# Four fused convolution layers: whole groups on chip and 64x32 matmul tiles in the second layer, a 12-strip loop in the last, repacked mixing weights, an earlier cap

**Trace summary.** One profiled execution on the slowest core, in us unless ns is written; L12 is line 12 of the kernel. 1 busy time (PEld: TensorE's weight loads), 2 busy tenths in 40 slices (PEclk: granted clock), 3 DMA queues, 4 the chain that ended last, 5 costly groups with the idle time before them and its releaser, 6 DMA issues.

```text
span 18224.3 us, 724769 instructions
## 1 busy us (share of the span) xinstructions
PE 15579.3 (85%) x325666; PEld 9240.6 (51%) x325666; DVE 12099.3 (66%) x12977; ACT 8875.3 (49%) x10480; POOL 143.8 (1%) x156
## 2 busy tenths in 40 slices
PE   9887787787888877888888888888888888888988
PEld 9854333333333334555555555555555555555555
DVE  5577444444555555777777777777777777777777
ACT  1111111112777765555555555555555555555555
POOL 0011000000000000000000000000000000000000
PEclk9998898888998889999999999999999999999999
DMA  6798776675555551111111111111111111111111
GB/s 204 166 319 301 116 123 118 120 127 110 119 121 124 122 112 33 39 40 38 38 40 40 38 42 38 39 41 38 38 42 38 38 42 38 39 41 38 42 38 37
DMA packets 1650626, 1494.67 MB, mean 82 GB/s; under 512 B 644708, under 2 KB 1590964, under 8 KB 1637172
## 3 DMA queue, kind: packets, MB, share of 16 engines
q1 hardware_dynamic: 1612468, 1309.83, 33.1%
q0 software_dynamic: 35072, 138.42, 2.1%
HBM read 906.87 MB, written 541.08 MB: 79 GB/s over the span
## 4 chain that ended last, share of the span: by engine, by line
PE 47%; issue 8%; ACT 7%; DVE 0%; ACTq 0%; DMA 0%; SPq 0%; DVEq 0%
PE l_ps_conv L1513 28%; PE l_ps_x L1490 5%; PE l_ps_x L1500 4%; PE l_ps_conv L1524 3%; PE l_ps_y L1490 2%; ACT l_wide L1659 2%; ACT l_grid L1668 2%; PE l_ps_y L1500 2%; PE l_ps_conv L1530 1%; ACT l_spectrum L1649 1%; ACT l_gated L1698 1%; PE l_ps_y L1471 0%; ACT l_turned L1640 0%; DVE l_acc L1796 0%; PE l_ps_x L1482 0%
## 5 line engine op out<-in xcount | busy, mean ns | idle before, releaser
L1513 PE MATMUL l_ps_conv<-l_grid,l_diag 32*32 32x512 f32 x147456 | 5144.4, 608 | 256.3 <-issue 247.2
L1796 DVE SCALAR_TENSOR_TENSOR l_acc<-l_grid,l_w_dw,l_acc 128x1024 f32<-128x1024 f32 x4096 | 5232.1, 1283 | 91.8
L1513 PEld LDWEIGHTS l_ps_conv<-l_grid,l_diag 32*32 32x32 f32 x147456 | 2977.5, 104 | 2241.5 <-issue 1182.8
L837 PE MATMUL dil_ps<-dil_normed,dil_taps 128*128 128x512 f32 (+1 forms) x4608 | 2054.1, 607 | 586.0 <-ACT dil_normed L814 586.0
L1777 DVE TENSOR_TENSOR l_wide<-l_wide,l_gain 128x1536 f32<-128x1536 f32 x1024 | 1754.8, 1755 | 1134.2 <-ACT l_wide L1659 1134.2
L1141 PE MATMUL dw_ps<-dw_padded,dw_band 64*64 64x512 f32 x14336 | 1677.8, 623 | 265.5 <-DVE dw_gate L1198 229.4
L837 PEld LDWEIGHTS dil_ps<-dil_normed,dil_taps 128*128 128x128 f32 x4608 | 893.6, 195 | 1746.4 <-issue 1745.5
L1698 ACT ACTIVATE l_gated<-l_ps_conv 128x512 f32<-128x512 f32 x1024 | 556.1, 595 | 2487.6 <-PE l_ps_conv L1513 2411.7
L863 DVE SCALAR_TENSOR_TENSOR dil_raw<-dil_ps,dil_bias,dil_raw 128x512 f32<-128x512 f32 (+1 forms) x768 | 574.3, 748 | 1414.9 <-PE dil_ps L837 1414.9
L814 ACT ACTIVATE dil_normed<-dil_raw,dil_norm_of 128x256 f32<-128x256 f32 (+4 forms) x144 | 374.3, 2647 | 2227.5 <-DMA dil_raw<-x 2122.1
L1786 DVE TENSOR_TENSOR l_gated<-l_gated,l_ps_conv 128x512 f32<-128x512 f32 x1024 | 657.1, 683 | 1075.9 <-ACT l_gated L1698 1075.6
(11 more groups left out here) (135 smaller groups left out, 16034.5 us busy)
## 6 DMA issues: line engine op xcount, KB each, us to landing
fwd_x<-in_x SPq DMA_DIRECT2D x128, 1024.0 KB, 7.6
inv_x<-in_x SPq DMA_DIRECT2D x128, 1024.0 KB, 13.7
x<-inv_x POOLq DMA_DIRECT2D x128, 1024.0 KB, 9.3
dw_x<-x SPq DMA_DIRECT2D x512, 256.0 KB, 5.1
l_x_in<-x SPq DMA_DIRECT2D x512, 256.0 KB, 5.0
l_x_res<-x SPq DMA_DIRECT2D x512, 256.0 KB
out_y<-l_x_res SPq DMA_DIRECT2D x512, 256.0 KB, 3.2
x<-dw_x SPq DMA_DIRECT2D x384, 224.0 KB
```

The lines of the kernel that those rows point to most:

```text
L837: last = nc.tensor.matmul(ps[m % 8][:, 0:j1 - j0, :], taps[:, g, kw, :], normed[c % NX][:, j0 - c0:j1 - c0, col:col + W], start=(kw == 0), ...
L1513: last = nc.tensor.matmul(ps_conv[jp, g, :, :], diag[gp, ct, t, :], grid[i][gp, ct, 2 * j + kh:2 * j + kh + 2, kw:kw + W], start=(t == 0), ...
L1796: nc.vector.scalar_tensor_tensor(acc[h][:, :, :], grid[i][:, PTS, h * HR + kh:h * HR + kh + HR, kw:kw + W], w_dw_s[:, PTS, t:t + 1], acc[h ...
```

**Timings so far.**

| what | value |
| --- | --- |
| median of three runs | 18214.96 us (18209.77 to 18244.98) |
| the profiled execution: time, span | 18225.99 us, 18224.3 us |
| TensorE matmul busy | 15579.3 us (85%) |
| VectorE busy | 12099.3 us (66%) |
| ScalarE busy | 8875.3 us (49%) |
| bytes moved | 1494.67 MB, mean 82 GB/s |

**Reference program.**

```python
x = x + L0(gn(x))   # rfft2, 32x32 modes kept, mixed over channels per mode, irfft2
x = x + L1(gn(x))   # 4 groups of 16 channels, 3x3, dilations 1, 6, 12, 18, plus bias
x = x + L2(gn(x))   # one 7x7 kernel for every channel (depthwise); y * tanh(softplus(y))
x = x + L3(gn(x))   # 64->384 channels, 8x8 patch rfft2 * filter, irfft2,
                    # 3x3 depthwise, gelu(x1) * x2, 192->64 channels
```

**Modification.** In the mixing stage the weights come as one array, already cut into chunks, and lie in a tile with the 64 output channels of a mode side by side. In the second layer a whole group of 16 channels of an image (32 or 36 columns) is on chip, all 8 slots hold rows that come out, and two buffers are in turn, each loaded and stored in two parts. Even and odd slots share 32 partitions. A 128x128 matmul becomes eight 64x32 tiles: the upper row half (h = 0) of an item and the lower one (h = 1) of the item two steps earlier are issued together, and rows across the ends of the slots are read with a shift of d columns. In the third layer VectorE caps batch k+1 after the products of batch k and ahead of its sums and statistics. In the last layer a turn of the loop holds 12 strips, with four strips ahead of the loop and four behind it.

```diff
-def spectral_mix(nc, w_real, w_imag, stats_dram, modes_in, modes_out, B):
+def spectral_mix(nc, w_modes, stats_dram, modes_in, modes_out, B):
...
-        w = [s.sbuf(f"w{i}", [P, C, MC]) for i in range(2)]
+        w = [s.sbuf(f"w{i}", [P, MC, C]) for i in range(2)]
...
-                    for half, src in enumerate((w_real, w_imag)):
-                        sp.dma_start(w[i][half * C:(half + 1) * C, :, :],
-                                     src.rearrange("c o x y -> c o (x y)")[:, :, bass.ds((pair * 2 + i) * MC, MC)]
-                                     ).then_inc(w_loaded[i], 16)
+                    sp.dma_start(w[i][:, :, :], w_modes[pair * 2 + i, :, :, :]).then_inc(w_loaded[i], 16)
...
-                            last = nc.tensor.matmul(mixed_ps[k % 8][:, j, :], chunk[i][:, m, :], w[i][:, :, m],
+                            last = nc.tensor.matmul(mixed_ps[k % 8][:, j, :], chunk[i][:, m, :], w[i][:, m, :],
...
+def mode_weights(w_real, w_imag):
+    w = np.concatenate([w.reshape(C, C, MODES * MODES).transpose(0, 2, 1) for w in (w_real, w_imag)])
+    return w.reshape(P, -1, 4 * MODES, C).transpose(1, 0, 2, 3)
...
+def dilated_layouts(weight, bias):
+    NG = len(DILATIONS)
+    slot, channel = slot_channel()
+    w = weight.reshape(NG, GROUP, GROUP, 3, 3)
+    taps = np.zeros((P, NG, 3, P), weight.dtype)
+    for kh in range(3):
+        at = (slot[:, None] - slot[None, :] + 1 - kh) % SLOTS == 0
+        p_in, p_out = np.nonzero(at)
+        taps[p_in, :, :, p_out] = w[:, channel[p_out], channel[p_in], kh, :].transpose(1, 0, 2)
+    return taps, bias.reshape(NG, GROUP).T[channel]
+def slot_channel():
+    p = np.arange(P)
+    return p // 32 * 2 + p % 2, p % 32 // 2
+def dilated_blocks(d):
+    whole = H // (SLOTS * d)
+    runs = [(0, whole * d, SLOTS - 1)]
+    left = H - whole * SLOTS * d
+    if left:
+        last, more = divmod(left, d)
+        if more:
+            runs.append((whole * d, whole * d + more, last))
+        runs.append((whole * d + more, (whole + 1) * d, last - 1))
+    return runs
...
-    NX = 3
+    NX = 2
     PAIR = BANK // W
-    LARGEST = 24
...
+    NPS = 7
+    runs = [dilated_blocks(d) for d in DILATIONS]
+    columns = [r[-1][1] for r in runs]
+    LARGEST = max(columns)
+    items = [n // PAIR for n in columns]
+    NI = sum(items)
+    first_item = [sum(items[:g]) for g in range(NG)]
+    split = [24, 18]
+    assert all(split[g % NX] % d == 0 for g, d in enumerate(DILATIONS))
+    parts = [[(0, split[g % NX] // d), (split[g % NX] // d, columns[g] // d)] for g, d in enumerate(DILATIONS)]
+    NK = max(len(r) for r in runs)
...
+    def transfers(dram, tile, b, g, part):
+        k0, k1 = parts[g][part]
+        whole = min(k1, H // (SLOTS * d))
+        for slot in range(SLOTS):
+            p0 = 32 * (slot // 2) + slot % 2
+            mine = tile[p0:p0 + 31:2, :, :]
+            v = dram[b, g * GROUP:(g + 1) * GROUP, :, :]
+            if whole > k0 and d == 1:
+                yield v[:, k0 * SLOTS + slot:(whole - 1) * SLOTS + slot + 1:SLOTS, :], mine[:, k0:whole, :]
+            elif whole > k0:
+                rows = v[:, k0 * SLOTS * d:whole * SLOTS * d, :].rearrange("c (k s r) w -> s c k (r w)", s=SLOTS, r=d)
+                yield rows[slot], mine[:, k0 * d:whole * d, :].rearrange("c (k r) w -> c k (r w)", r=d)
+            if k1 > whole:
+                first = whole * SLOTS * d + slot * d
+                n = min(d, H - first)
+                if n > 0:
+                    yield v[:, first:first + n, :], mine[:, whole * d:whole * d + n, :]
...
+            def load(b, g, part):
+                for src, dst in transfers(x, raw[g % NX], b, g, part):
+                    sp.dma_start(dst, src).then_inc(loaded[g % NX][part], 16)
+            def store(b, g, part):
+                for dst, src in transfers(y, raw[g % NX], b, g, part):
+                    sp.dma_start(dst, src).then_inc(stored[g % NX][part], 16)
+            for g in range(NX):
+                for part in range(2):
+                    load(0, g, part)
+            def image(b, last):
+                for g in range(NG):
+                    for part in range(2):
+                        sp.wait_ge(measured, b * NI + last_item(g, part))
+                        store(b, g, part)
+                        ahead = g + NX
+                        if ahead < NG or not last:
+                            sp.wait_ge(stored[g % NX][part], landed(b, g, part))
+                            if ahead < NG:
+                                load(b, ahead, part)
+                            else:
+                                load(b + 1, ahead - NG, part)
+                with sp.Fori(0, B - 1) as b:
+                    image(b, False)
+            image(B - 1, True)
...
+                for g in range(NG):
+                    i = g % NX
+                    for part in range(2):
+                        act.wait_ge(loaded[i][part], landed(b, g, part))
+                    before = (g - NX) % NG
+                    end = first_item[before] + items[before] + (NI if g >= NX else 0)
+                    act.wait_ge(item_done, b * DONE[NI] + (DONE[end] if g < NX else DONE[NI] + DONE[end - NI]))
+                    for n, (j0, j1, last) in enumerate(runs[g]):
+                        scale = norm_of[:, g, n, b, :]
+                        nc.scalar.activation(normed[i][:, j0:j1, MARGIN:MARGIN + W], raw[i][:, j0:j1, :], ACT.Identity,
+                                             scale=scale[:, 0:1], bias=scale[:, 1:2]).then_inc(normed_ready, 1)
...
+            def tap(m, h, j, kw):
+                g = group_of(m)
+                d, n = DILATIONS[g], columns[g]
+                c0 = (m - first_item[g]) * PAIR
+                shift = d if (h, j) == (0, 3) else -d if (h, j) == (1, 0) else 0
+                col = MARGIN + (kw - 1) * d
+                a0, a1 = max(c0, -shift), min(c0 + PAIR, n - shift)
+                if a0 >= a1:
+                    return
+                alone = d > 1 and (j == 0 and c0 < d or j == 3 and c0 >= n - d)
+                edge = max(a0, min(a1, n - d)) if h == 1 and j == 3 and not alone else a1
+                for f0, f1 in ((a0, edge), (edge, a1)):
+                    if f0 < f1:
+                        last = nc.tensor.matmul(
+                            ps[m % NPS][32 * j:32 * j + 32, f0 - c0:f1 - c0, :],
+                            taps[64 * h:64 * h + 64, g, kw, 32 * j:32 * j + 32],
+                            normed[g % NX][64 * h:64 * h + 64, f0 + shift:f1 + shift, col:col + W],
+                            start=(kw == 0 and (h == 0 or alone)), stop=(kw == 2 and f1 == a1 and (h == 1 or alone)))
+                if kw == 2:
+                    last.then_inc(item_done if h else upper_done, 1)
+                for step in range(NI + LAG):
+                    m, late = step, step - LAG
+                    if m < NI:
+                        g = group_of(m)
+                        if m == first_item[g]:
+                            pe.wait_ge(normed_ready, b * NORMS + norms_before(g, len(runs[g])))
+                        pe.wait_ge(item_added, b * NI + m + 1)
+                    if late >= 0:
+                        pe.wait_ge(upper_done, b * UPPER[NI] + UPPER[late + 1])
+                    nc.tensor.sem_inc(may_multiply, 1)
+                    for kw in range(3):
+                        for j in range(4):
+                            if m < NI:
+                                tap(m, 0, j, kw)
+                            if late >= 0:
+                                tap(late, 1, j, kw)
...
+                for g in range(NG):
+                    for item in range(items[g]):
+                        m = first_item[g] + item
+                        dve.wait_ge(item_done, b * DONE[NI] + DONE[NI] + DONE[m + 1])
+                        here = raw[g % NX][:, item * PAIR:item * PAIR + PAIR, :]
+                        nc.vector.scalar_tensor_tensor(here, ps[m % NPS][:, :, :], bias[:, g:g + 1], here,
+                        dve.wait_ge(item_added, b * NI + m + 1 + NPS)
+                        nc.vector.bn_stats(stats[:, m, :], here).then_inc(measured, 1)
+                    dve.wait_ge(measured, b * NI + first_item[g] + items[g])
+                    nc.vector.sem_inc(may_aggregate, 1)
+                    for part, (j0, j1, _) in enumerate(runs[g]):
+                        last = nc.vector.bn_aggr(image_moments[:, part, g, :],
+                                                 stats[:, first_item[g] + j0 // PAIR:first_item[g] + j1 // PAIR, :])
+                last.then_inc(aggregated, 1)
...
+            def cap(b, k):
+                for i, (t, v) in enumerate(blocks_of(k)):
+                    top = gate_of(k, i, v)
+                    dve.wait_ge(exp_ready, b * (NT * NBL) + 2 * k + i + 1)
+                    nc.vector.tensor_scalar(top, top, CAP, None, ALU.min).then_inc(cap_ready, 1)
             with dve.Fori(0, B) as b:
+                cap(b, 0)
```

(128 more changed lines are left out.)

77 lines of the change are left out of this document (16 added, 61 removed).

**Effect.** The edit saved 5.0% of the run time.

The changed kernel takes 17310.08 us (median of four runs, 17307.01 to 17322.24) beside 18229.97 us for the kernel before, a ratio of 0.9496 (95% interval 0.9484 to 0.9508). That is 920 us less, where 1,505 us were forecast, and 110 us above the end of the range.

A forecast was written before the change was run, and what follows sets the result against it. Layers run one after another, so gains add: 840 + 350 + 265 + 50 = 1,505 us less, 16,710 us (16,300 to 17,200). Second layer: TensorE and transfers close, with serial buffer waits; third: TensorE begins to bind.

The forecast's parts named there:

- the early cap of the third layer: Third layer: ScalarE's wait for VectorE's cap, some 510 us over 160 batches, shrinks until TensorE begins to bind; 350 us less.
- The second layer: Second layer: about 2,640 us falls to 1,800 us with eight 64x32 tiles side by side and no halo rows; 840 less.
- the transfers: Second layer: without the halo rows 268 of 313 MB are left, so 1,560 us of DMA engine time.
- The feared case: Row halves take turns: second layer's TensorE work doubles to 3,060 us, kernel near 18,400 us; chance of slower 0.05.
- The last layer: Last layer's loop: some 56 turns become 15 or so, 41 x 6.5 us; 265 us less.
- The price of a turn: Last layer: each loop turn costs TensorE 4.42 us without work and 2.1 us of slower matmuls.
- The mixing: Mixing stage: matmuls of 226.7 us near 136.2 us over contiguous columns, chunk stores keep part of the 90 us; 50 less.

**Why the prediction was wrong.**

The direction was right; the time was forecast at 16,710 us, at most 17,200 us, and 17,310 us were measured. The kernel became 920 us faster because the second layer lost 977 us, and it did not become faster by more because the early cap of the third layer cost 277 us and the last layer gave 133 us, half of what was forecast.

- **The step that failed: the early cap of the third layer, 350 us less.** The prediction took ScalarE's wait for VectorE's cap as time to win, since "an early cap follows two products and not the sums and statistics". The third layer went from 2,341 to 2,618 us, so this term missed by 627 us. ScalarE's wait for the cap did fall, from 320.7 to 15.4 us over the 96 larger batches. What the prediction left out is what now stands behind the cap. VectorE takes its instructions in order (it stood 20.48 us in a cap with its products ready and the sums behind it), so the sums and the measuring of a tile wait for the next batch's Exp, which waits for a normalising, which waits for a load, which is issued only after a tile is measured and its stores are issued. ScalarE's wait for loads rose from 90 to 646 us. With VectorE's old order put back, cap behind the sums, the layer took 2,338 us; with the cap kept early and the loads issued ahead of the stores, 2,053 us. So with the loads no longer behind the stores the early cap goes with a layer 288 us shorter than before the change (how much of this the sooner loads give with the late cap was not run; its waits for loads were 103 us in all), and while they are behind the stores it costs 277 us. The trace of the kernel before shows the seed of it: ScalarE already waited 90 us for these loads in 31 pieces of up to 5.1 us, so about every second tile had no slack to spend. (The forecast called 510 us over all 160 batches a like rate to 320.7 us over 96, which would be 535 us; the trace has 502 us of these waits.)
- **The second layer: right mechanism, too small a gain (840 forecast, 977 measured).** TensorE was forecast at 1,530 us and took 1,531 us; eight tiles of 64x32 do run side by side. The mis-sized term was the transfers: 1,560 us of engine time were forecast, and the layer with its serial waits at 1,800 us. The DMA engines were busy 69.3% of 1,572 us, 1,090 us. With two of three taps left out, so that TensorE had 655 us, the layer ran at 1,294 us: TensorE and not the transfers sets its pace. The forecast started from a layer of 2,640 us, which counts 92 us that TensorE waited ahead of the layer's first matmul; from the first to the last matmul it was 2,549 us. Of the 977 us, 523 us are less matmul time (2,054 to 1,531 us) and 454 us less time without matmuls (495 to 41 us). Before, the transfers of this layer took 68.1% of 2,549 us, 1,736 us, for 304.5 MB; now 1,090 us for 260.5 MB. Why the engine time fell by more than the bytes was not tried, nor what whole groups on chip and the smaller transfers each gave.
- **The feared case did not come.** The strongest way to a slower kernel was named as the two row halves of the array taking turns, with the second layer's matmul time doubled to 3,060 us. It was 1,531 us, and even with all upper halves of a step issued ahead of all lower ones 1,605 us. The Trainium skill, "TensorEngine Tiling (Array Packing)", Key Properties, says that different tiles can load weights and multiply in parallel. The trace agrees for the matmuls: one record (half of an fp32 matmul) per 61 ns with eight tiles (1,531.15 us / 25,200), against one per 113 ns with four in the third layer (1,624.2 us / 14,336).
- **The last layer: 265 forecast, 133 measured.** The price of a turn was right: 4.65 us without work and 2.2 us of slower matmuls in the changed kernel, where 4.42 and 2.1 us were read before the change. By the two programs 39 turns were saved, 41 in the forecast. Putting back only the loop of four strips cost 286 us. What the prediction left out is that the rest of the layer does not stay as it was. At the depthwise matmuls, where a turn's wait shows, TensorE gained 154 us of waits for its own instructions (247.2 to 92.8 us) and 28 us of matmul time (5,144 to 5,117 us); at the matmuls that write l_ps_y it lost 117 us of such waits (94.5 to 211.9 us) and 40 us of matmul time (910 to 950 us). With the four-strip loop in the changed program, the waits for its own instructions came to 755 us in the layer, against 655 us with the same loop in the kernel before, if on another chip; an estimate from whole times and the lengths of the other stages makes the layer some 100 us longer with that loop in the changed program. What does this stays open. The Trainium skill, "Runtime: NRT & Kernel Launch", Instruction fetch mechanics, says that a taken branch whose target lies outside the current two-page window stalls until the target page is fetched. The trace has a wait at the turns, of 4.42 us before and 4.65 us after the change; that it is such a fetch no run shows.
- **The mixing: 50 forecast, 66 measured.** The matmuls went from 226.7 to 131.6 us, below the 136.2 us of as many matmuls of this width over contiguous columns; VectorE's copies, which wait for the store of each chunk, keep 31 us of TensorE's time. No run put the old weight layout back, so that the layout is what made the matmuls shorter is argued and not shown.

Against their forecasts the third layer came out 627 us longer and the last layer 132 us longer, the second layer 137 us shorter and the mixing 16 us shorter: 606 us in all, where the whole forecast was 600 us too low. That the second layer gave more than forecast hid part of the third layer's miss, and that was luck.

**What to carry to other kernels.**

Before an instruction is moved ahead on an in-order engine, list what then stands behind it and follow each of these to what it releases; if one of them leads through a store and a load back to what the moved instruction waits for, the move closes a loop, and the loop's length can become the new period (here 40 us a tile, over 64 tiles in 2,618 us). A sign of it in the profile before was a small wait for loads, 90 us in 31 pieces. Issuing the loads ahead of stores that they do not depend on shortened the loop by some 10 us and was worth 565 us here.

**What the runs showed of the hardware that was not expected.**

The order in which the 64x32 tiles are issued mattered little: the up to 24 matmuls of a step in two blocks, each on one row half, made the layer 3 to 4% longer than in alternation (1,635 us in one run, against 1,572 to 1,587 us). And the time that DMA engines were busy did not follow the bytes: 260.5 MB took 69.3% of 1,572 us in the new layout, 304.5 MB took 68.1% of 2,549 us in the old.

Within a layer, TensorE's granted clock (a mean over the stretch, between the levels of 1.2 and 2.4 GHz, where 1 is the higher) was lower where TensorE stood still for longer. In the second layer it rose from 0.90 to 0.98 as the time without matmuls fell from 495 to 41 us, and with one tap of three it was 0.75 with 639 of 1,294 us without matmuls. In the third layer it fell from 0.90 to 0.85 as TensorE's wait for VectorE grew from 406 to 714 us. From one layer to another this does not carry over: in the last layer it was 0.99, though 1,170 of 11,099 us were without matmuls.
